# Last image's tokens stored in two parts, squares shared with DVE, second 5x5 stage without cleared inputs, window rows side by side

## What was changed

The last image's tokens are stored in two halves of 96 channels (`AT_ONCE`); the end of `attention` waits for the first half alone, and the second 5x5 stage waits for the other (`held`) on SP ahead of its fourth group's load. Of the last image's squares, every second pair of pixel rows is squared by one ACT instruction without accumulation, and DVE sums it. In the second 5x5 stage nothing but the output buffers is cleared, ACT issues the first group's load, POOL fetches the two tables, and DVE rounds one of them ahead of its layer-norm steps. The windows' rows stand 4 partitions apart in both kinds of stages, so that 72 rows (5x5) and 104 rows (13x13) are filled without gaps, and a 13x13 load takes four transfers in place of eight. The cut diff (renamed constants and new semaphores left out):

```diff
@@ -167,16 +167,13 @@
         ahead = (a < TR // 2) == plane.turned
-        for x in range(SIDE[k]):
-            at = SIDE[k] * a + x
-            eng.dma_start(tile[at:at + PITCH[k] * (kw // SIDE[k] - 1) + 1:PITCH[k]].rearrange("p s h b c i -> p s (h b c i)"),
-                          dram(plane.t, plane.at(x - k // 2, (a + 2) % TR, 0, first) + (1 if ahead else 0),
-                               [[SIDE[k] * plane.col, kw // SIDE[k]], [TW * plane.col, NT], [1, plane.B * count * SL]])
-                          ).then_inc(signal, 16)
+        eng.dma_start(tile[a:a + TR * (kw - 1) + 1:TR].rearrange("p s h b c i -> p s (h b c i)"),
+                      dram(plane.t, plane.at(-(k // 2), (a + 2) % TR, 0, first) + (1 if ahead else 0),
+                           [[plane.col, kw], [TW * plane.col, NT], [1, plane.B * count * SL]])
+                      ).then_inc(signal, 16)
@@ -191,20 +188,19 @@
 STORES = 16 * 2
-SIDE = {5: 1, 13: 2}
-PITCH = {5: 6, 13: 9}
-LOADS = {5: 16 * TR, 13: 16 * TR * 2}
+LOADS = 16 * TR
 STEPS = {5: 8, 13: 16}
 GC = 2 * SETS * SET
+AT_ONCE = 3 * GC
 QH = SETS * SET
 GROUPS = C // GC
-ROWS5 = PITCH[5] * band(5)[0]
+ROWS5 = TR * band(5)[0]
 EDGES = 3
@@ -212,7 +208,7 @@
 BANDS_PS = 4
-ROWS = {13: 116, 5: ROWS5 + 2 * EDGES}
+ROWS = {13: TR * band(13)[0], 5: ROWS5 + 2 * EDGES}
@@ -968,21 +964,14 @@
         def _(sp):
-            if not ahead:
-                spare = bands[1]
-                sp.dma_start(spare[:, 0:TW * 128], fetch[0]).then_inc(tables_loaded, 16)
-                sp.dma_start(spare[:, TW * 128:TW * 128 + C * STEPS[5]], fetch[1]).then_inc(tables_loaded, 16)
-            sp.wait_ge(step, 1)
             load_windows(sp, sums, sums_src, K5, 0, 2, sums_loaded)
-            if not ahead:
-                sp.wait_ge(cleared_by_pool, 1)
-            for g in range(ahead, WINDOWS):
-                if not ahead:
-                    sp.wait_ge(cleared_by_pool, g + 2)
+            for g in range(ahead or 1, WINDOWS):
                 load_windows(sp, z[g], src, K5, g * GC, GC, in_loaded[g])
                 then, u = g + WINDOWS, g % OUTS
+                if held is not None and then * GC == AT_ONCE:
+                    sp.wait_ge(held, BY_ROW)
                 if then < GROUPS:
@@ -1032,10 +1021,9 @@
             if not ahead:
-                pool.wait_ge(cleared_by_pool, 1)
-                for u in range(WINDOWS):
-                    pool.memset(flat(z[u]), 0.0).then_inc(cleared_by_pool, 1)
-                    pool.wait_ge(cleared_by_pool, u + 2)
+                spare = bands[1]
+                pool.dma_start(spare[:, 0:TW * 128], fetch[0]).then_inc(tables_loaded, 16)
+                pool.dma_start(spare[:, TW * 128:TW * 128 + C * STEPS[5]], fetch[1]).then_inc(tables_loaded, 16)
                 for u in range(OUTS):
@@ -1044,33 +1032,34 @@
         def _(dve):
-            dve.memset(sums[:].rearrange("p s h b c i -> p (s h b c i)"), 0.0).then_inc(step, 1)
-            dve.wait_ge(sums_loaded, LOADS[5])
+            if not ahead:
+                dve.wait_ge(tables_loaded, 32)
+                dve.tensor_copy(rounded(tables.taps[:, :]), bands[1][:, TW * 128:TW * 128 + C * STEPS[5]]
+                                ).then_inc(tables_rounded, 1)
+            dve.wait_ge(sums_loaded, LOADS)
             s1, s2 = [sums[:, :, 0, :, n].rearrange("p s b i -> p (s b) i") for n in range(2)]
             dve.tensor_scalar_mul(by_tile(mean), s1, 1.0 / C).then_inc(step, 1)
+            dve.wait_ge(step, 1)
+            dve.tensor_mul(square[:, :], mean[:, :], mean[:, :]).then_inc(step, 1)
             dve.wait_ge(step, 2)
-            dve.tensor_mul(square[:, :], mean[:, :], mean[:, :]).then_inc(step, 1)
-            dve.wait_ge(step, 3)
             dve.scalar_tensor_tensor(by_tile(rs), s2, 1.0 / C, by_tile(square), ALU.mult, ALU.subtract
                                      ).then_inc(step, 1)
-            dve.wait_ge(step, 4)
+            dve.wait_ge(step, 3)
             dve.tensor_scalar(rs[:, :], rs[:, :], 0.0, LN_EPS, ALU.max, ALU.add).then_inc(step, 1)
             dve.reciprocal(rs[:, :], rs[:, :]).then_inc(step, 1)
-            dve.wait_ge(step, 6)
+            dve.wait_ge(step, 5)
             dve.tensor_mul(mean[:, :], mean[:, :], rs[:, :]).then_inc(step, 1)
             dve.tensor_copy(by_channel(scale), alike(rs)).then_inc(step, 1)
+            dve.wait_ge(step, 7)
+            dve.tensor_copy(by_channel(shift), alike(mean)).then_inc(step, 1)
             dve.wait_ge(step, 8)
-            dve.tensor_copy(by_channel(shift), alike(mean)).then_inc(step, 1)
-            dve.wait_ge(step, 9)
                     there = g % WINDOWS < ahead
-                    dve.wait_ge(in_loaded[g % WINDOWS], LOADS[5] * (g // WINDOWS + 1 - there) + 16 * (not there))
+                    dve.wait_ge(in_loaded[g % WINDOWS], LOADS * (g // WINDOWS + 1 - there) + 16 * (not there))
                 for n in range(PARTS):
@@ -1084,6 +1073,9 @@
         def _(act):
+            if not ahead:
+                load_windows(act, z[0], src, K5, 0, GC, in_loaded[0])
+                load_inside(act, z[0], inside_in, in_loaded[0])
             act.preload_act_table_set("sqrt_and_others")
@@ -1094,8 +1086,6 @@
                                ).then_inc(tables_rounded, 1)
-                act.activation(rounded(tables.taps[:, :]), spare[:, TW * 128:TW * 128 + C * STEPS[5]], ACT.Copy
-                               ).then_inc(tables_rounded, 1)
                 act.wait_ge(tables_rounded, 2)
@@ -1376,8 +1370,11 @@
                     sp.wait_ge(sq_done, PJ * (image + 1))
-                store_rows(sp, tok, image, Y[image][:, :, 0:C, :], 0, C, stored)
-                if image < B - 1:
+                if image == B - 1:
+                    store_rows(sp, tok, image, Y[image][:, :, 0:AT_ONCE, :], 0, AT_ONCE, stored)
+                    store_rows(sp, tok, image, Y[image][:, :, AT_ONCE:C, :], AT_ONCE, C - AT_ONCE, rest_stored)
+                else:
+                    store_rows(sp, tok, image, Y[image][:, :, 0:C, :], 0, C, stored)
                     store_rows(sp, sums_dst, image, Y[image][:, :, C:CS, :], 0, 2, stored)
@@ -1533,6 +1530,18 @@
+            def squares_of_last(jp):
+                act.wait_ge(tok_done, (B - 1) * (PJ // 2) + jp + 1)
+                if jp % 2:
+                    need(act, pair_summed, jp // 2)
+                    act.activation(of_pair[:, :, :], Y[B - 1][:, :, 0:C, 1 + jp], ACT.Square).then_inc(pair_squared, 1)
+                    return
+                for q in range(2):
+                    need(act, sq_done, (B - 1) * PJ + jp + q)
+                    act.activation(junk[:, :], Y[B - 1][:, q, 0:C, 1 + jp], ACT.Square,
+                                   accum_out=Y[B - 1][:, q, CY:CS, 1 + jp]).then_inc(sq_done, 1)
@@ -1586,9 +1595,10 @@
                     squares(done, NCH - 1)
-            for group in range(NCH):
-                squares(B - 1, group)
-            act.wait_ge(sq_done, PJ * B)
+            for jp in range(PJ // 2):
+                squares_of_last(jp)
+            act.wait_ge(sq_done, PJ * B - PJ // 2)
+            act.wait_ge(pair_summed, PJ // 4)
             store_rows(act, sums_dst, B - 1, Y[B - 1][:, :, C:CS, :], 0, 2, stored)
@@ -1710,6 +1720,10 @@
+            def sum_squares(jp):
+                dve.wait_ge(pair_squared, jp // 2 + 1)
+                dve.tensor_reduce(Y[B - 1][:, :, CY, 1 + jp], of_pair[:, :, :], AX_X, ALU.add).then_inc(pair_summed, 1)
@@ -1735,6 +1749,9 @@
                 add_residual(B - 1, group)
+                if group:
+                    sum_squares(2 * group - 1)
+            sum_squares(2 * NCH - 1)
@@ -2120,14 +2138,14 @@
                 omni(nc, B, "omni1", y, y_sums, tables5, tiles, ins["inside"], mixa, ahead=2, behind=att_mix.load)
-            attention(nc, B, keep, att_mix, mixa, y, y_sums, tok, tok_sums)
+            attention(nc, B, keep, att_mix, mixa, y, y_sums, tok, tok_sums, tok_stored)
         weights = FeedForwardWeights(m, ins)
             omni(nc, B, "omni2", tok, tok_sums, tables5, tiles, ins["inside"], mixf, weights=weights,
-                 fetch=(ins["select5"], taps_d), behind=ffn_mix.load)
+                 fetch=(ins["select5"], taps_d), behind=ffn_mix.load, held=tok_stored)
         feed_forward(nc, B, weights, keep, ffn_mix, mixf, tok, out, result_stored)
@@ -2161,11 +2179,11 @@
                 col = d + TW - 1 - w
-                select13[:, K13 * a + d, w, PITCH[13] * (col // 2) + 2 * a + col % 2] = 1
+                select13[:, K13 * a + d, w, TR * col + a] = 1
             for d in range(K5):
                 kind = 1 if col < K5 // 2 else 2 if col >= TW + K5 // 2 else 0
-                select5[:, 2 * (K5 * a + d), w, PITCH[5] * col + a] = 1
+                select5[:, 2 * (K5 * a + d), w, TR * col + a] = 1
                 select5[:, 2 * (K5 * a + d) + 1, w, ROWS5 + a // 2 * EDGES + kind] = 1
```

(18 more changed lines are left out.)

## The program it belongs to

```python
# convolution block
x_pw = bn(einsum("bchw,oc->bohw", x, pw_w)) + x
y = gelu(bn(dwconv13x13(x_pw)) + bn(x_pw * dw1_w), approximate=False)
# attention half
tok = y as (B, H*W, C)
xs = layernorm_over_channels(tok)
xi = omni(xs)             # a0*x + a1*dw1x1 + a2*dw3x3 + a3*dw5x5: one 5x5 depthwise convolution
k, v, r = xi @ wk.T, xi @ wv.T, sigmoid(xi @ wr.T)
v = wkv(decay0, first0, k, v)                 # scan over the pixels by rows
v = wkv(decay1, first1, k by columns, v)      # scan over the pixels by columns
tok = tok + gamma1 * ((r * v) @ wo.T)
# feed-forward half
xi = omni(layernorm_over_channels(tok))       # the second 5x5 stage
out = tok + gamma2 * (sigmoid(xi @ wr2.T) * (square(relu(xi @ wk2.T)) @ wv2.T))
```

## Baseline

| what | value |
|---|---|
| time, median of 3 runs | 876.57 us (875.18 to 908.88) |
| the profiled execution's own time | 878.67 us |
| its span on the slowest core | 876.9 us (cores 864.4 to 876.9) |
| PE / DVE / ACT / POOL busy | 76% / 64% / 58% / 37% of the span |

### One profiled run, no edit

How to read it: one execution, slowest core, us unless ns; L and a number is a source line. 1 busy time by engine, 2 the same in 40 slices (tenths; PEclk the granted TensorE clock), 3 DMA queues, 4 the chain that set the end, 5 groups by cost and what they waited for, 6 DMA issues and landing times. The chain is left out here.

```text
span 876.9 us, 14115 instructions; the slowest of 8 cores (864.4 to 876.9 us)
## 1 busy us (share of the span) xinstructions
PE 664.7 (76%) x5312; PEld 521.6 (59%) x5312; DVE 564.1 (64%) x757; ACT 512.0 (58%) x1086; POOL 325.1 (37%) x305
## 2 busy tenths in 40 slices
PE   4987989946964966963834582379649999999997
PEld 3976868835852531311413581168538888888886
DVE  3365445459960687999999961379915555555554
ACT  2654545544522686887886984646336465564653
POOL 5420000000000577898897600800315354353443
PEclk9997989977996987996985897579969999999999
DMA  8968853424769030070000037676799200100101
GB/s 189 301 164 222 252 191 121 154 85 128 248 179 199 17 84 1 1 128 0 1 0 0 1 73 174 189 197 226 220 203 213 60 19 16 32 16 17 33 16 32
DMA packets 60861, 96.50 MB, mean 110 GB/s; under 512 B 8184, under 2 KB 44073, under 8 KB 60553
## 3 DMA queue, kind: packets, MB, share of 16 engines
q1 hardware_dynamic: 55883, 88.71, 37.6%
q0 software_dynamic: 1248, 3.65, 1.6%
q10 hardware_dynamic: 3662, 3.24, 1.3%
HBM read 60.36 MB, written 35.22 MB: 109 GB/s over the span
## 5 line engine op out<-in xcount | busy, mean ns | idle before, releaser
L1990 POOL TENSOR_TENSOR hidden_part<-hidden_whole,hidden_part 128x448 fp32r<-128x448 f32 x84 | 94.0, 1153 | 136.3 <-ACT hidden_part L1969 136.2
L274 PE MATMUL omni_ps<-conv_windows,conv_bands 114*56 114x112 f32 x1536 | 83.8, 267 | 31.2 <-DVE conv_windows L1081 29.9
L274 PEld LDWEIGHTS omni_ps<-conv_windows,conv_bands 114*56 114x56 f32 x1536 | 77.0, 133 | 40.4 <-issue 25.5
L1879 PE MATMUL f_out_ps<-hidden_part,ffn_wv_parts 128*128 128x448 f32 (+1 forms) x420 | 90.7, 370 | 0.7 <-POOL hidden_part L1990 0.7
L274 PEld LDWEIGHTS dw_ps<-conv_windows,conv_bands 116*56 116x56 f32 x1536 | 75.3, 133 | 10.1 <-ACT conv_out L890 7.5
L274 PE MATMUL dw_ps<-conv_windows,conv_bands 116*56 116x112 f32 (+1 forms) x1536 | 80.6, 264 | 0.7 <-DMA conv_windows<-x_pointwise 0.7
L1879 PEld LDWEIGHTS f_out_ps<-hidden_part,ffn_wv_parts 128*128 128x128 f32 (+1 forms) x420 | 72.3, 177 | 14.2 <-POOL hidden_part L1990 5.7
L2025 DVE TENSOR_SCALAR hidden_whole<-f_hid_ps 128x448 f32<-128x448 f32 x84 | 52.2, 622 | 32.1 <-POOL hidden_part L1990 19.3
L1136 ACT ACTIVATE conv_out<-omni_ps 120x224 f32<-120x224 f32 x96 | 29.3, 378 | 64.1 <-PE omni_ps L274 45.3
L1420 PE MATMUL proj_ps<-mixT_low,kvr_weights_low 128*128 128x448 f32 x84 | 42.7, 592 | 28.3 <-ACT k_all L1484 27.0
L1033 POOL MEMSET omni_zero<- 128x1 f32 x2 | 0.2, 98 | 172.1 <-POOLq L708 130.9
(11 more groups left out here) (208 smaller groups left out, 1596.4 us busy)
## 6 DMA issues: line engine op xcount, KB each, us to landing
conv_windows<-x_pointwise SPq DMA_DIRECT2D x44, 208.0 KB
conv_windows<-y_gelu SPq DMA_DIRECT2D x28, 288.0 KB
conv_windows<-tok SPq DMA_DIRECT2D x24, 288.0 KB
ffn_tok<-tok SPq DMA_DIRECT2D x4, 1344.0 KB, 21.1
y_gelu<-conv_out SPq DMA_DIRECT2D x11, 448.0 KB
att_mix<-conv_out SPq DMA_DIRECT2D x11, 448.0 KB
ffn_mix<-conv_out SPq DMA_DIRECT2D x11, 448.0 KB
mix_low_and_ends<-att_mix SPq DMA_DIRECT2D x16, 224.0 KB, 5.9
```

What stands on the lines that cost most here:

```text
L274: mm = pe.matmul(bank[half * HALF:half * HALF + TP, :, :, lo:hi], bands[0:ROWS[k], at:at + TP], windows[0:ROWS[k], :, half * SETS + q // S ...
L1879: return pe.matmul(bank, rounded(w), rounded(x), start=start, stop=stop)
L1990: pool.tensor_tensor(rounded(kk[n % 2][1][:, h, :]), whole[h % KW], kk[n % 2][0][:, h, :], ALU.subtract).then_inc(kl_ready, 1)
```

## A guess before measuring

The prediction took the token transfers to bound the kernel where the change acts; VectorE's start 2 to 4 us sooner and most of a 6 us gap made about 8 us, for 869 us, 860 to 877 at 8 in 10.

## Timing with the edit

Change in run time: +4.8%.

The changed kernel is slower: its two comparable executions took 916.76 and 918.91 us, a ratio of 1.048 to the kernel before (95% interval 1.0445 to 1.0516).

The account below looks back on a forecast made before the run.

Parts of the forecast that it names:

- the rows side by side: Window rows of the 5x5 and 13x13 stages: save no matmul time and should leave loads elsewhere as long as before.
- VectorE's earlier start: Second 5x5 stage: VectorE begins 2 to 4 us sooner, not 17, because the remaining bytes share the engines.
- a gap before the third group's load: Second 5x5 stage: the gap before the third group loses most of its 6 us.
- The stage did start earlier: Second 5x5 stage: starts near 544 us, 7 us earlier, with half the last image's tokens not awaited and squares ending sooner.
- strongest way to the other side: Sums' load queues behind the half store, VectorE waits for tables: start about 9 us late, vanished gap returns 6, 879 us.
- The squares end sooner: Last image's squares, ahead of the second 5x5 stage: they end about 3.5 us sooner.
- The clears of 10.65 us: Start of the second 5x5 stage: POOL's clears of the first three buffers go (10.7 us); ACT issues the first load at once.

Follow-up runs that it names:

- rows104: The changed kernel with its 5x5 matmuls spanning 104 partitions in place of 78 (added rows have zero weights, window buffers partly cleared first): 880.35 us, ratio 1.0032 to the kernel before.
- before78: The kernel before with only its 5x5 windows' rows 4 partitions apart in place of 6, so 5x5 matmuls span 78 rows: ratio 1.0355 to the kernel before.

## Looking back

### Why the prediction was wrong

The forecast was 869 us, 8 us faster; the measured time was 4.8% slower, with 916.76 and 918.91 us.

**The step that failed.** The prediction said that the rows side by side would "save no matmul time" and leave the loads as long as they were, and so gave them no term in its sum. At the upper clock level, 1.00, that holds: the median 5x5 matmul takes 258 ns over 78 partitions (the changed kernel), 104 (rows104) and 114 (the kernel before) alike. But the change cut the span of the 5x5 matmuls from 114 partitions to 78, and with it the clock that TensorE was granted. On the slowest core TensorE ran without a gap from 590 to 650 us at a granted clock of 0.50, where before it was at 1.00 from 590 to 620 us; the median 5x5 matmul went from 258 to 394 ns. That core lost 30 us between the second 5x5 stage's first scaling and the feed-forward, and 11 us up to the last image's store, where the first 5x5 stage alone grew from 53 to 65 us at a mean granted clock of 0.70 in place of 0.95: together 42 of the 50 us by which this core's span grew.

**This is the main cause of the measured outcome, shown from both sides.** The kernel before with the 5x5 rows side by side and nothing else changed took 905.22 and 913.17 us, 3.55% more than the kernel before (2.87 to 4.23). The changed kernel with its 5x5 matmuls widened to 104 partitions, by rows that multiply zero weights, took 877.33 to 882.87 us, 0.32% more than the kernel before (0.06 to 0.58), with 258 ns for the median 5x5 matmul on all eight cores. In the second 5x5 stage the added rows were zeros on both sides, so it was not more data worth multiplying that brought the clock back, but the height of the instruction, the number of partitions that it spans: 104 in place of 78.

Busy time alone didn't raise this clock. The stretches of matmuls over 104 and 114 partitions reach 1.00 with TensorE busy for 15.00 of 15 us; over 78 partitions, on the slowest core after the change, TensorE was busy for 60.00 of 60 us and the clock stayed at 0.50.

**VectorE's earlier start, a second step that failed.** The prediction let VectorE's first scaling in the second 5x5 stage come 2 to 4 us sooner and, with a gap before the third group's load that was to close, counted on about 8 us. The stage did start earlier: 11 to 13 us after the last image's store was begun, where it had been 17 to 19 us, 5 to 7 us of the 7 that were forecast. But the first scaling then came 25.7 to 30.5 us after the stage's start instead of 15.8 to 17.3, so that from the store to the first scaling the cores took 37.5 to 42.8 us against 33.2 to 36.2. The end of the half store put off (its last transfers landed at 553.2 us on the slowest core), 1.7 MB of tables and the loads were under way together in those microseconds (a DMA share of 0.80 and 212 GB/s from 550 to 577 us on the slowest core, 0.69 and 190 GB/s on the same core before).

How much of the time this step is worth can be read where the clock is up again. In the kernel widened to 104 partitions the cores took about 113 us from the last image's store to the feed-forward's first transpose, where they had taken 108.6 us (medians of the cores): 5 us more, where the prediction counted on some 8 less. That kernel also clears buffers, so a part of the 5 us can be theirs. When its later loads and the weights were held back in addition, until the loads needed sooner had landed, the first scaling came some 6 us sooner after the stage's start (25.2 to 26.5 us in place of 30.2 to 32.8), but the way from there to the feed-forward grew to 74 to 77 us from 68 to 74, and the time stayed at 876.86 to 881.12 us. So an earlier first scaling alone was worth nothing here.

The prediction named a late start of VectorE as its strongest way to the other side, some 9 us late for 879 us, and held it unlikely. That the widened kernel comes out near that time is in part luck: it carries clears that the changed kernel lacks, and it reached the last image's store 3 us sooner than the kernel before (medians of the cores, 525.6 and 529.0 us).

On the slowest core after the change three queues were filled at the stage's start (SP, ACT and GpSimd issued from 549.88, 549.89 and 550.42 us on), and the tables, the sums and the first load landed 16.5, 22.0 and 27.2 us after it. No run shows why they landed that late, or how much of it came from their being under way together.

**What was right.** The squares end sooner: ACT issues the sums' store 2.05 us after the last image's store is begun on the slowest core, where it was 4.8 us (3.5 us of gain were forecast, 2.6 to 3.6 came by core). The clears of 10.65 us are gone. They had also spaced the loads behind the tables and the sums, but no run shows that this spacing was worth time. At the upper clock level (1.00) the gap before the third group's load is gone too: it was 4.6 us on the slowest core before, not the 6 us that the prediction took for it (those were three gaps of 1.0, 4.6 and 0.6 us), and core 1 of the kernel widened to 104 partitions shows none. The scaling itself kept its price (1212 and 1216 ns).

**Left open.** Which cores get stuck differs: core 0 after the change was at 1.00 from 572 to 613 us and finished in 869.1 us, core 2 never rose in that stage. Every rise over 78 partitions came just behind a burst of four band-building matmuls over 128 partitions (on core 3 near 590 us, for one), but core 2 ran such bursts too and didn't rise. No run tried a height between 78 and 104, so where between them the change lies is not known. Whether the half store or the first load keeps the tables waiting wasn't tried apart. The 13x13 loads in four transfers weren't tried alone either: ahead of the 13x13 matmuls the wait for them went from 0.7 to 3.8 us on the profiled cores, but these matmuls ended 175 to 180 us after the program's start, and 175 to 183 us in the kernel before.

### What to carry to other kernels

Before shrinking the partition span of a matmul, look at the granted clock of its stage: here an instruction that costs the same at a clock of 1.00 (258 ns over 78, 104 and 114 partitions) still decided the clock, and padding with zero rows was worth some 38 us more than the clears that it needs (917 to 919 us without the added rows, 877 to 883 us with them). When spans of cores spread after a change, put spans and granted clocks side by side first. And when waits come out of the head of a stage, look at what then lands there together: here, with a DMA share of 0.80 on the slowest core, the start of the stage moved 5 to 7 us ahead and its first scaling came 25.7 to 30.5 us after it in place of 15.8 to 17.3. Add up the bytes that the stage needs before trusting an earlier start; putting the first-needed transfers first brought the first operation 6 us ahead here, but no time, as a later load came late instead (VectorE waited 5.3 us for it on core 1).

### What the runs showed of the hardware

Same 56 columns of weights, same 112 columns of data: over 104 partitions two stretches of 15 us ran at 1.00 with TensorE busy for 15.00 and 13.10 us (234 and 240 matmuls, rows104, core 1, 590 to 620 us), over 78 four ran at 0.50 with TensorE busy for 15.00 us of each (126 to 147 matmuls, after, core 2, 590 to 650 us). The lower clock goes with a longer weight load as well: its median on core 2 was 129 ns before and 217 ns after. And the lower level wasn't final: core 5 of before78, with 78 rows, rose from 0.50 to 1.00 near 635 us, in the middle of its stage, with 282 matmuls in the next 15 us.

What came ahead of the rises differs too. On the 16 profiled cores with 78 rows (the changed kernel, and the kernel before with its rows side by side) the clock rose 29 times within a 5x5 stage, each time within 2 us of the end of a burst of four band-building matmuls over 128 partitions. On the 16 with 114 or 104 rows (the kernel before, and the changed kernel widened to 104), seven rises came 4 to 17 us after the last such burst, with no matmuls but the 5x5 ones between. So in these traces the matmuls over 78 partitions never raised the clock by themselves, and those over 104 or 114 did.
